# First MLP product of batches 1 to 3: seven products of half blocks per pair of blocks instead of eight

### What does this kernel compute?

```python
B, Q, D, F = 4, 512, 512, 2048            # as the kernel names them
h = _layer_norm(x, ln_mlp_scale, ln_mlp_offset)
h = jax.nn.gelu(h @ w_fc1 + b_fc1, approximate=False) @ w_fc2 + b_fc2
return x + h
```

### What does the change do?

For batches 1 to 3, blocks i and i + 8 of `w_fc1` form a pair. The two blocks (as two halves of the inner dimension by two blocks of outputs) and the batch's rows (two halves of the inner dimension by two halves of 256 rows) are taken as 2x2 matrices, and the product of the two is made by seven products of quarters instead of eight. Each is 6 matmuls of 256 columns. Four sums of the weights (`weight_sums` on GpSimd, split by `sums_hi` and `sums_lo`) and four of the rows (`terms` on VectorE, split by `terms_hi` and `terms_lo`) are made ahead, the weight sums of pairs 1 to 7 from the end of batch 0 on, one pair ahead, and those of pair 0 in batch 0; the raw weights are loaded once more for them. Seven additions per pair put the products together (`add`), and the first product is copied out of its bank by ScalarE (`p1`). TensorE does products one to six in a row, then the second products of both blocks of the pair before, then the seventh. Batch 0 keeps the product of whole blocks. The scales of rows and weights are four times smaller, so that the sums fit. The core of the diff:

```diff
+NF = FC // 2
+HB = 2 * P
+NE = 14
+PRODUCTS, SUMS = 7, 7
+(E_B11, E_B21, E_B22, E_T1, E_T2, E_T3, E_T4) = range(0, NE, 2)
...
+        xt = vblk[:, 24:28].rearrange("p k n -> p (k n)")
+        xe = vblk16[:, 28:32].rearrange("p k a n -> p (k a n)")[:, 0:2 * NE * P].rearrange("p (a n) -> p a n", a=2)
+        w_raw = ls[:, 0].rearrange("p (f n) -> p f n", f=2)
+        w_sum = ls[:, 1].rearrange("p (k n) -> p k n", k=4)
+        u2, t5 = xh[:, 0:HB], xh[:, HB:2 * HB]
+        p1 = xs[:].rearrange("p a d -> p (a d)").bitcast(F32)[:, 0:HB]
+        spare16 = qk_flat[:, 4 * Q:8 * Q].bitcast(F16)
+
+        def sum_halves(i):
+            flat = (ph[:].rearrange("p a n -> p (a n)"),
+                    pt_hi[:].rearrange("p a j t -> p (a j t)"),
+                    hT[:].rearrange("p a e t -> p (a e t)"),
+                    spare16[:, 0:2048], spare16[:, 2048:4096],
+                    vblk16[:, 22:24].rearrange("p k a n -> p (k a n)"),
+                    vblk16[:, 0:2].rearrange("p k a n -> p (k a n)"),
+                    vblk16[:, 2:4].rearrange("p k a n -> p (k a n)"))[i]
+            return flat.rearrange("p (a k n) -> p a k n", a=2, k=4)
+
+        def mlp_tile(k):
+            if k < TPB:
+                return k
+            b, r = divmod(k, TPB)
+            return TPB * b + r // 2 + 2 * (r % 2)
...
+            def turn_terms(b, u):
+                sp.wait_ge(s_elo, 2 * (b - 1) + u + 1)
+                if b == 3:
+                    sp.wait_ge(s_prod, PRODUCTS * NF)
+                for a in range(2):
+                    sp.dma_start_transpose(mlp_rows_at(b)[:, u, a * NE:(a + 1) * NE, :], xe[:, a]).then_inc(s_hm[b], 16)
+
+            def load_raw(i):
+                if i:
+                    sp.wait_ge(s_wsum, i)
+                else:
+                    sp.wait_ge(s_plo, ATT)
+                for half in range(2):
+                    at = (i + NF * half) * BLK
+                    sp.dma_start(w_raw[:, half], w12_d[:, at:at + BLK]).then_inc(s_raw, 16)
+
...
+            load_raw(0)
+            turn_terms(1, 0)
+            load_raw(1)
+            turn_terms(1, 1)
+            load_raw(2)
+            load_raw(3)
+            store_rows(0)
+            load_raw(4)
+            load_raw(5)
+            turn_terms(2, 0)
+            load_raw(6)
+            load_raw(7)
+            turn_terms(2, 1)
+            store_rows(1)
+            turn_terms(3, 0)
+            turn_terms(3, 1)
+            store_rows(2)
+            store_rows(3)
...
+            def terms_lo(p, first):
+                pool.wait_ge(s_ehi, p + 1)
+                if first:
+                    g.tensor_tensor(xe[:, 1, 0:BLK], xt[:, 0:BLK], xe[:, 0, 0:BLK], ALU.subtract)
+                    g.tensor_tensor(xe[:, 1, BLK:2 * BLK], xt[:, BLK + HB:2 * BLK + HB], xe[:, 0, BLK:2 * BLK], ALU.subtract)
+                else:
+                    g.tensor_tensor(xe[:, 1, 2 * BLK:NE * P], xt[:, 2 * BLK + HB:4 * BLK], xe[:, 0, 2 * BLK:NE * P],
+                                    ALU.subtract).then_inc(s_elo, 1)
+
+            def weight_sums(i, first):
+                a11, a12 = w_raw[:, 0, 0:HB], w_raw[:, 0, HB:2 * HB]
+                a21, a22 = w_raw[:, 1, 0:HB], w_raw[:, 1, HB:2 * HB]
+                if first:
+                    pool.wait_ge(s_raw, 32 * (i + 1))
+                    if i:
+                        pool.wait_ge(s_slo, i)
+                    g.tensor_tensor(w_sum[:, 0], a21, a22, ALU.add).then_inc(s_wchain, 1)
+                    g.tensor_tensor(w_sum[:, 2], a11, a21, ALU.subtract)
+                else:
+                    pool.wait_ge(s_wchain, 2 * i + 1)
+                    g.tensor_tensor(w_sum[:, 1], w_sum[:, 0], a11, ALU.subtract).then_inc(s_wchain, 1)
+                    pool.wait_ge(s_wchain, 2 * i + 2)
+                    g.tensor_tensor(w_sum[:, 3], a12, w_sum[:, 1], ALU.subtract).then_inc(s_wsum, 1)
...
+            for n in range(B * FC):
+                b, f = divmod(n, FC)
+                k = TPB * (b + 1)
+                pool.wait_ge(s_gelu, n + 1)
+                if n >= 2:
+                    pool.wait_ge(s_fc2, n - 1)
+                g.tensor_scalar(gh[:, n % 2, 0], g32[:, n % 2], up[:, UP_G:UP_G + 1], 1.0,
+                                ALU.mult, ALU.mult).then_inc(s_ghi, 1)
+                if b + 1 < B:
+                    if f in (1, 2):
+                        rstd_mlp(k + f - 1)
+                    if f in (7, 8):
+                        rstd_mlp(k + f - 5)
+                    if f in (3, 4):
+                        affine_mlp(k + f - 3)
+                    if f in (9, 10):
+                        affine_mlp(k + f - 7)
+                    if f in (6, 12):
+                        terms_lo(2 * b + f // 12, True)
+                    if f in (7, 13):
+                        terms_lo(2 * b + f // 13, False)
+                if n in (5, 11):
+                    weight_sums(0, n == 5)
+                if n in (14, 15):
+                    weight_sums(1, n == 14)
+                if b == 1 and f % 2 and f // 2 + 2 < NF:
+                    weight_sums(f // 2 + 2, True)
+                    weight_sums(f // 2 + 2, False)
+                if f >= 12:
+                    add_crow_mlp(TPB * b + f - 12)
...
+            def terms_hi(p):
+                act.wait_ge(s_terms, p + 1)
+                if p:
+                    act.wait_ge(s_hm[(p - 1) // 2 + 1], 32 * ((p - 1) % 2 + 1))
+                a.activation(xe[:, 0, 0:BLK], xt[:, 0:BLK], ACT.Copy)
+                a.activation(xe[:, 0, BLK:NE * P], xt[:, BLK + HB:4 * BLK], ACT.Copy).then_inc(s_ehi, 1)
+
+            def sums_hi(i):
+                act.wait_ge(s_wsum, i + 1)
+                if i == 6:
+                    act.wait_ge(s_fc1, FC)
+                a.activation(sum_halves(i)[:, 0], w_sum, ACT.Copy, scale=up[:, UP_W1:UP_W1 + 1]).then_inc(s_shi, 1)
+
+            def gelu(out, src, f):
+                o = V_BFC1 + f
+                return a.activation(out, src, ACT.Gelu, scale=dn_f[:, 0:1], bias=vec[:, o:o + 1])
...
+            for n in range(FC):
+                act.wait_ge(s_fc1, n + 1)
+                if n >= 2:
+                    act.wait_ge(s_g, n - 1)
+                gelu(g32[:, n % 2], kvp[n % 2][:], n).then_inc(s_gelu, 1)
+                if n == 0:
+                    w_hi(MLP_AHEAD)
+                if n == 1:
+                    w_hi(MLP_AHEAD + 1)
+                    w_hi(MLP_AHEAD + 2)
+                    for k in late_blocks(0):
+                        w_hi(k)
+                if n:
+                    for k in late_blocks(n):
+                        w_hi(k)
+                if n in (6, 12):
+                    terms_hi(n // 12)
+                if n == 12:
+                    sums_hi(0)
+            for b in range(1, B):
+                for i in range(NF):
+                    k = NF * (b - 1) + i
+                    n = FC * b + 2 * i
+                    if b == 1 and i + 1 < NF:
+                        sums_hi(i + 1)
+                    act.wait_ge(s_prod, PRODUCTS * k + 1)
+                    if k:
+                        act.wait_ge(s_comb, SUMS * (k - 1) + 3)
+                    a.activation(p1, kvp[0][:, 0:HB], ACT.Copy).then_inc(s_p1, 1)
+                    act.wait_ge(s_comb, SUMS * k + 4)
+                    gelu(g32[:, 0], g32[:, 0], i).then_inc(s_gelu, 1)
+                    if b + 1 < B and i in (3, 6):
+                        terms_hi(2 * b + i // 6)
+                    act.wait_ge(s_comb, SUMS * k + 7)
+                    gelu(g32[:, 1], g32[:, 1], NF + i).then_inc(s_gelu, 1)
...
+            def rows_step(b, f):
+                k = TPB * (b + 1)
+                for r, at in enumerate((1, 2, 7, 8)):
+                    if f == at + 1:
+                        norm_mlp(k + r)
+                for r, at in enumerate((1, 2, 7, 8)):
+                    if f == at:
+                        stats_mlp(k + r)
+                if f in (5, 11):
+                    terms(2 * b + f // 11)
+
+            def terms(p):
+                b11, b21 = xt[:, 0:HB], xt[:, HB:2 * HB]
+                b12, b22 = xt[:, 2 * HB:3 * HB], xt[:, 3 * HB:4 * HB]
+                t1, t2, t3, t4 = (xt[:, (4 + r) * HB:(5 + r) * HB] for r in range(4))
+                dve.wait_ge(s_mxa, TPB + 2 * p + 2)
+                link(v.tensor_tensor(t1, b12, b11, ALU.subtract))
+                v.tensor_tensor(t3, b22, b12, ALU.subtract)
+                link(v.tensor_tensor(t2, b22, t1, ALU.subtract))
+                v.tensor_tensor(t4, b21, t2, ALU.subtract).then_inc(s_terms, 1)
+
+            def sums_lo(i):
+                dve.wait_ge(s_shi, i + 1)
+                v.scalar_tensor_tensor(sum_halves(i)[:, 1], w_sum, up[:, UP_W1:UP_W1 + 1], sum_halves(i)[:, 0],
+                                       ALU.mult, ALU.subtract).then_inc(s_slo, 1)
+
+            def add(out, a_, b_, count):
+                v.scalar_tensor_tensor(out, a_, 1.0, b_, ALU.mult, ALU.add).then_inc(s_comb, 1)
```

(207 more changed lines are left out.)

31 lines of the change are left out of this document (12 added, 19 removed).

### Where does the old version spend its time?

One profiled execution on the slowest core, in us unless ns is written; L12 is line 12 of the kernel. 1 busy time (PEld: TensorE's weight loads), 2 busy tenths in 40 slices (PEclk: granted clock), 3 DMA queues, 4 the chain that ended last, 5 costly groups with the idle time before them and its releaser, 6 DMA issues.

```text
span 922.5 us, 12112 instructions
## 1 busy us (share of the span) xinstructions
PE 910.4 (99%) x4185; PEld 478.9 (52%) x4185; DVE 603.9 (65%) x1001; ACT 384.8 (42%) x1012; POOL 379.5 (41%) x394
## 2 busy tenths in 40 slices
PE   8999999999999999999999999999999999999998
PEld 6888534444445788833444444444444444444443
DVE  5988888887766898878888886666543243332112
ACT  2473475565553166357565555534211111111111
POOL 0581115455441590111756764256635335441111
PEclk9999999999999999999999999999999999999999
DMA  9935423356877615401345476710011011001001
GB/s 330 343 121 180 106 66 92 71 90 117 193 182 184 216 57 175 134 12 35 69 81 102 92 183 171 228 23 12 11 58 18 18 46 23 12 11 47 1 1 46
DMA packets 147522, 91.35 MB, mean 99 GB/s; under 512 B 120450, under 2 KB 121090, under 8 KB 146436
## 3 DMA queue, kind: packets, MB, share of 16 engines
q1 hardware_dynamic: 146884, 89.94, 37.5%
q10 hardware_dynamic: 576, 0.62, 0.2%
HBM read 56.99 MB, written 4.19 MB: 66 GB/s over the span
## 4 chain that ended last, share of the span: by engine, by line
PE 83%; issue 6%; POOL 4%; ACT 2%; DVE 2%; DMA 2%; SPq 0%; DVEq 0%; POOLq 0%
PE kvp L1243 17%; PE pair L1258 17%; PE pair L1206 14%; PE acc L1228 14%; PE kvp L1140 12%; PE pair L1162 6%; POOL x L470 2%; PE acc L1152 1%; ACT ls L625 1%; PE kvp L1183 1%; DMA hT<-xs 1%; POOL ls L480 1%; POOL xs L448 1%; DMA pt_hi<-ph 0%; DMA ls<-ctxT_dram 0%
## 5 line engine op out<-in xcount | busy, mean ns | idle before, releaser
L1073 DVE SCALAR_TENSOR_TENSOR qk_bias<-qk_bias,up 128x512 f16<-128x512 f32 x64 | 72.9, 1139 | 191.9 <-POOL qk_bias L546 191.9
L1258 PE MATMUL pair<-mreg,qk_bias 128*128 128x512 f16 x768 | 176.1, 379 | 0.2 <-DVE qk_bias L1073 0.2
L1206 PE MATMUL pair<-mreg,hT 128*128 128x512 f16 x768 | 171.6, 379 | 2.7 <-DMA hT<-xs 2.7
L690 ACT ACTIVATE qk_bias<-kvp,vec,dn_f 128x512 f32<-128x512 f32 x64 | 49.7, 777 | 209.2 <-PE kvp L1243 208.8
L1243 PE MATMUL kvp<-mreg,vreg 128*128 128x512 f16 x576 | 132.2, 379 | 0.0
L625 ACT ACTIVATE ls<-ls,ntop 128x64 f32<-128x64 f32 x512 | 125.2, 333 | 0.0
L1206 PEld LDWEIGHTS pair<-mreg,hT 128*128 128x128 f16 x768 | 74.6, 98 | 96.6 <-issue 4.4
L1258 PEld LDWEIGHTS pair<-mreg,qk_bias 128*128 128x128 f16 x768 | 74.9, 98 | 91.3 <-DVE qk_bias L1073 1.4
L1228 PE MATMUL acc<-vreg,pt_hi 128*128 128x512 f16 x512 | 115.8, 379 | 0.5 <-DMA pt_hi<-ph 0.5
L546 POOL TENSOR_SCALAR qk_bias<-qk_bias,up 128x512 f16<-128x512 f32 x64 | 45.6, 712 | 165.0 <-ACT qk_bias L690 164.7
L480 POOL TENSOR_TENSOR ls<-ls,tot 128x1024 f32<-128x1024 f32 x32 | 61.2, 1912 | 74.6 <-DVE tot L896 74.6
(11 more groups left out here) (130 smaller groups left out, 1215.6 us busy)
## 6 DMA issues: line engine op xcount, KB each, us to landing
vreg<-weights_dram SPq DMA_DIRECT2D x48, 512.0 KB, 6.1
ls<-w_dram SPq DMA_DIRECT2D x32, 256.0 KB, 2.9
mreg<-weights_dram SPq DMA_DIRECT2D x15, 512.0 KB, 5.7
x<-x_dram SPq DMA_DIRECT2D x4, 1024.0 KB, 5.7
vreg<-w_dram SPq DMA_DIRECT2D x4, 1024.0 KB, 5.4
mreg<-w_dram SPq DMA_DIRECT2D x4, 1024.0 KB, 7.2
y_dram<-x SPq DMA_DIRECT2D x16, 256.0 KB, 2.1
qk_bias<-rows_dram SPq DMA_DIRECT2D x2, 256.0 KB, 5.8
```

Source lines behind the costliest of these rows:

```text
L1073: v.scalar_tensor_tensor(gh[:, slot, 1], g32[:, slot], up[:, UP_G:UP_G + 1], gh[:, slot, 0], ALU.mult, ALU.subtract).then_inc(s_g, 1)
L1206: last = t_.matmul(pairs[slot][:, grp * BLK:(grp + 1) * BLK], hT[:, slot, half * C + c, :], m16[:, grp * GH:(grp + 1) * GH, b, c, mhalf, : ...
L1258: last = t_.matmul(pairs[q // 2][:, (q % 2) * BLK:(q % 2 + 1) * BLK], gh[:, f % 2, half, q * P:(q + 1) * P], w[:, whalf], start=(f == 0 an ...
```

### How long did it take before?

| what | value |
|---|---|
| median of 3 runs | 926.34 us (924.61 to 927.24) |
| the profiled execution, its own time | 924.25 us |
| its span | 922.5 us |
| TensorE busy, of the span | 910.4 us, 99% |
| VectorE, ScalarE, GpSimd busy, of the span | 603.9, 384.8, 379.5 us |
| 790 to 850 us: TensorE, VectorE, ScalarE, GpSimd busy of 60 us | 60.00, 18.94, 10.22, 21.88 us |
| 850 to 910 us: the same | 60.00, 8.27, 9.34, 7.97 us |
| granted clock, whole span | 1.0 |
| row work of the MLP on GpSimd: multiply and add, 128x512, mean | 1266 and 1593 ns |
| VectorE's low half of gelu, mean; one that began beside a GpSimd tensor operation | 1082 ns; 1.75 us |

### What happened to the run time?

The edit cost 7.7% of the run time.

The changed kernel takes 997.86 us (median of 4 runs, 995.22 to 998.36), the kernel before it beside 926.79 us: a ratio of 1.0766 with a 95% interval of 1.074 to 1.0792, slower by 71 us. The range ended at 988 us.

A forecast was written before the change was run, and what follows sets the result against it. TensorE was taken to bound the MLP part. 926.3 us before, plus 8 and 4 for pairs without weight sums, 30 for batch 1's six pairs and 5 for row work, came near 973; predicted 972 us, range 950 to 988.

The forecast's parts named there:

- The main cause: In batch 1 weight sums and their halves precede VectorE's first addition, which the fifth product awaits; it ends near 8.2 us.
- The wait in every pair: Fifth product waits for VectorE's first addition behind the low half: 10.8 us per pair, 0.45 more; 8 us over 17 pairs.
- The saving: TensorE's first product in the MLP: seven eighths of the columns, 0.65 us less per pair, 15.5 us over 24 pairs.
- The batch 1 term: Six pairs making the next weight sums take 15.3 us each, 5 us more: 30 us, plus 5 us for row work.
- The row work on GpSimd: In three of batch 1's six pairs row work stands ahead on GpSimd; 5 us of it estimated to count.
- The sums themselves: GpSimd's four 256-wide weight sums in batch 1 come to about 2.6 us, from 1.91 for 1024 wide, mostly fixed cost.
- The other pairs: The 17 pairs without weight sums: 8 us for the loop, some 4 us for GpSimd contention and outputs at batch ends.
- The way to the other side: Handoffs hidden behind the four products and earlier work, only the column saving shows: near 911 us; chance of faster 0.04.

### Why was the prediction right in its main mechanism and wrong in its size?

The prediction said 972 us (its sum came to 973), range 950 to 988; the kernel took 997.86 us, 71 us more than the kernel before.

**The main cause, right.** It was said that the fifth product of each pair of blocks waits for a chain over ScalarE, GpSimd and VectorE, which in batch 1 also holds the making of the next pair's weight sums, because their high and low halves stand in the engines' order ahead of ScalarE's copy of the first product and of VectorE's first addition. This is shown: with nothing but these two operations moved to a later place in the pair, the kernel took 957.55 us instead of 997.86, and TensorE's 40.4 us of waits for the copy became 0.6 us. Their place in the order is the largest part of the loss, 38 to 40 of 71 us, and this holds the slower clock behind the waits. In one detail the prediction was off: in batch 1 the long wait stands ahead of the fourth product, which needs the copy, where it had four products done before the wait. That moved the pair's time little, as the fifth product's addition ended at 726.14 us and the fifth product started at 726.19 us in the pair looked at.

**The wait in every pair, right.** It was said that VectorE makes the low half of gelu of a pair's second block ahead of the next pair's first addition, that the pair so takes 10.8 us instead of 10.37, and that contention with GpSimd adds to it. Undisturbed pairs, those in which nothing else comes in the way, take 10.70 us. With that low half moved behind the next pair's first two additions, and nothing else moved, the kernel took 969.18 us, and its undisturbed pairs 9.76 us. This is the second part, 25 to 29 us; together the two moves gave 66 to 68 us.

**The saving, right.** Seven eighths of the first product's columns were said to save 0.65 us a pair, where nothing waits. With the low half moved, the undisturbed pairs took 9.76 us against 10.37 before, 0.61 us less.

**The batch 1 term, mis-sized.** The step that failed is "the pair takes 15.3 us, 5 us more. Six pairs: 30 us", and 5 us for the row work ahead of them. These pairs cost 53.3 us more, not 35. Three things were missing, sized from the timeline by the time from the seventh product's end to the fifth's start (8.25 us in the prediction) and from the fifth's start to the next seventh's (6.5 us at full clock):

- The clock. The sum put nothing for it and gave no reason, though its own figures (an addition that ends near 8.2 us, products that fill 2.6) hold a wait of over 5 us in each of the pairs. After these waits TensorE ran at 1.2 GHz for some 5 us, and the six pairs took 1.6 to 2.2 us more for the same work behind the fifth product's start, 11.5 us in all, and the seventh pair 1.6 us more (8.11, 8.39, 8.72 us and so on, less 6.5 us each). With 48 idle matmuls (their results are overwritten) put into each of the six pairs' waits the kernel took 987.72 us, which shows 7 to 11 us of it, by the ratios and by the spans. The Trainium skill (TensorE: Matmul & The Clock Gate, Part 1: The HAM clock gate) says that "the default state is throttled, and activity releases the throttle". By that rule a wait of this length costs the work behind it also, and the trace agrees: granted clock 0.50 from 686.6 to 691.6 us.
- The row work on GpSimd. It was put at 5 us over three pairs. Four pairs have it ahead of the sums: two with a multiplication and an addition (2.9 us), one with the rows' scale and the last part of the split of the row terms, and the first, where GpSimd waits for VectorE's statistics behind three output tiles. In these the chain is 10.6 to 10.9 us long, in the two others 8.9: 8 us in all, 3 more than predicted. This split is read from the timeline; no run took the row work away.
- The sums themselves. Four of 256 columns were put at 2.6 us, from 1.91 us for 1024 columns and the reading that this is mostly fixed cost. Alone each took 0.72 us, 2.9 us for four, and GpSimd's multiplication of 512 columns 1.26 us in the same kernel, so well under half of a 256-column sum is fixed cost. In the two pairs without row work the sums took 3.5 us beside VectorE's operations, and the chain was 0.6 us longer than the 8.25 us; at that, 3.6 us over six pairs.

11.5, 3 and 3.6 make 18.1 us, and 18.3 were missing in these pairs.

**The other pairs, a little low.** 8 and 4 us had been given for the 17 pairs without weight sums, 12 in all; they took 16.6 us more than before, of which 1.6 is the clock in the seventh pair of batch 1. Contention is more frequent than was assumed: seven of the sixteen pairs of batches 2 and 3 take 11.59 us or more against the undisturbed 10.70 us, in the ones looked at because a GpSimd addition or row operation runs beside the low half, or because output tiles stand ahead. Short waits at the two ends of the MLP, 3.2 us, had no term. 18.3, 4.6 and 3.2 us are the 26 us between 972 and 997.86.

**The way to the other side, 911 us if only the columns counted, did not come.** Even with both moves the kernel took 929.44 us, ratio 1.0056 to before. The waits that are left there sum to 16.7 us, more than the 15.5 us that the seven products save: the weights' low half (5.8 us, in the pair looked at because GpSimd's row work beside it doubled it), additions behind row work (4.5 us), rows that are transposed late (3.6 us), second products that wait for gelu's low half at the start and the end (2.2 us), the copy (0.6 us). Whether another order of these brings the kernel below the time of before was not tried.

### What carries over to other kernels?

A saving of an eighth of the bound engine's columns is worth 0.6 us a pair here; the additions it brings turn the open pipeline (a block's work could be a whole product late) into a loop in which the next pair's fourth and fifth product need what VectorE and ScalarE do first. Walk the in-order lists of the other engines and ask of each short operation that the bound engine waits for what stands ahead of it: two moves in the lists, with no work removed, gave back 66 to 68 of 71 us. And give every wait of several microseconds on TensorE a second price, the slower clock behind it.

### What did the runs show of the hardware?

- The clock fell behind waits shorter than the big ones, but not each time. After 0.56 and 1.96 us of waiting it fell once (granted 0.66 from 681 to 686 us, with the weight halves moved); in the same kernel it stayed at 1.00 after one wait of 2.18 us. In the changed kernel it fell after one wait of 2.13 us (0.66 from 797 to 802 us). With the idle matmuls in, waits of 2.16 and 0.55 us were followed by a fall in one pair and like ones by none in three others.
- VectorE's operations with two tensor operands in SBUF take about twice as long beside GpSimd: the low half from 0.75 to 1.63 us, the weights' low half from 1.28 to 2.28 us. Additions with one operand in PSUM kept their 0.42 us beside GpSimd (one began 0.08 us after GpSimd's multiplication, in the kernel with both moves). The Trainium skill (SBUF — State Buffer, SBUF: two separate sides) states that the shared pair of ports is an exclusive lock and names a VectorE operation with two such inputs as one that needs it; the traces agree, with these numbers.
- 256-column float16 matmuls with a new weight load each start 0.109 us apart (0.656 us for six), against 0.108 for half of a 512-column one: weight loads of 98 to 107 ns still cost next to nothing there.
